# Moving a sigmoid and a gated product from Pool to one vector operation

### What does this kernel compute?

```python
k = jnp.exp(jnp.minimum(xk @ tm_Wk, K_CLAMP))
v = xv @ tm_Wv
r = xr @ tm_Wr
kv = k * v
...
def step(carry, inp):
    sk, skv = carry
    kt, kvt = inp
    out = (first * kt + sk, first * kvt + skv)
    return ((kt + decay * sk, kvt + decay * skv), out)
...
wk, wkv = _wkv(k, kv, decay, first)
rwkv = jax.nn.sigmoid(r) * (wkv / (wk + K_EPS))
x = x + rwkv @ tm_Wo
```

### What does the change do?

The sigmoid (L411) and the product (L422) leave Pool. In their place the vector engine computes (tanh + 1) times the numerator in one operation per chunk, which is twice the gated numerator; the denominator, still on Pool, is doubled to match by a second operation in the same instruction.

```diff
                 def denominator(c):
                     pool.wait_ge(d_wk.handle, d_wk.at(b, c + 1))
                     fence(pool)
-                    pool.tensor_scalar(tile[11 + c % 2][:], tile[11 + c % 2][:], K_EPS, None, ALU.add).then_inc(d_den.handle, 1)
+                    pool.tensor_scalar(tile[11 + c % 2][:], tile[11 + c % 2][:], K_EPS, 2.0, ALU.add, ALU.mult).then_inc(d_den.handle, 1)
...
-                def sigmoid(c):
-                    pool.wait_ge(d_act.handle, d_act.at(b, UC + c + 1))
-                    fence(pool)
-                    pool.tensor_scalar(tile[13 + c][:], tile[13 + c][:], 0.5, 0.5, ALU.mult, ALU.add).then_inc(d_sgm.handle, 1)
-                def gate_sum(c):
-                    pool.wait_ge(d_sgm.handle, d_sgm.at(b, c + 1))
-                    pool.wait_ge(d_sums.handle, d_sums.at(b, c + 1))
-                    pool.tensor_tensor(tile[13 + c][:], tile[13 + c][:], tile[9 + c % 2][:], ALU.mult)\
-                        .then_inc(d_gated.handle, 1)
...
+                def gate(c):
+                    kv = tile[9 + c % 2][:]
+                    dve.wait_ge(d_act.handle, d_act.at(b, UC + c + 1))
+                    dve.wait_ge(d_sums.handle, d_sums.at(b, c + 1))
+                    dve.scalar_tensor_tensor(out=tile[13 + c][:], in0=tile[13 + c][:], scalar=1.0, in1=kv,
+                                             op0=ALU.add, op1=ALU.mult).then_inc(d_gated.handle, 1)
...
                 slot(13)
+                given(b, gate, 0)
                 given(b, inverse, 0, 0)
...
                 given(b, present, 2)
+                given(b, gate, 1)
                 given(b, inverse, 1, 0)
...
                 given(b, present, 3)
+                given(b, gate, 2)
                 given(b, inverse, 2, 0)
...
                 slots(21, 23)
+                given(b, gate, 3)
                 given(b, inverse, 3, 0)
```

More of the change, by code:

```diff
@@ L218, in build @@
         d_kr, d_v, d_act, d_kv, d_rw, d_o, d_x1 = sem("d_kr", 2 * UC), sem("d_v", UC), sem("d_act", 2 * UC), sem("d_kv", UC), sem("d_rw", UC), sem("d_o"), sem("d_x1")
-        d_clip, d_sgm, d_sums, d_wk, d_den = (sem(n, UC) for n in ("d_clip", "d_sgm", "d_sums", "d_wk", "d_den"))
+        d_clip, d_sums, d_wk, d_den = (sem(n, UC) for n in ("d_clip", "d_sums", "d_wk", "d_den"))
         d_gated = sem("d_gated", UC)
@@ L474, in pool_d @@
                 given(b, denominator, 0)
-                given(b, sigmoid, 0)
-                given(b, sigmoid, 1)
                 slots(11, 13)
@@ L479, in pool_d @@
                 given(a, channel_rstd, "ffn1")
-                given(b, gate_sum, 0)
                 slot(13)
@@ L483, in pool_d @@
                 slot(14)
-                given(b, gate_sum, 1)
-                given(b, sigmoid, 2)
                 slot(15)
@@ L489, in pool_d @@
                 given(b, quotient, 1)
-                given(b, gate_sum, 2)
-                given(b, sigmoid, 3)
                 slots(17, 19)
                 given(b, denominator, 3)
-                given(b, gate_sum, 3)
                 slots(19, 22)
```

### What does the profiler show before the change?

How to read it: one execution, slowest core, us unless ns; L and a number is a source line. 1 busy time by engine, 2 the same in 40 slices (tenths; PEclk the granted TensorE clock), 3 DMA queues, 4 the chain that set the end, 5 groups by cost and what they waited for, 6 DMA issues and landing times.

```text
span 1507.3 us, 21550 instructions
## 1 busy us (share of the span) xinstructions
PE 1188.7 (79%) x6720; PEld 898.2 (60%) x6720; DVE 1006.4 (67%) x2545; ACT 497.2 (33%) x910; POOL 504.4 (33%) x457
## 2 busy tenths in 40 slices
PE   3575989989999889898855288677868867785987
PEld 3353777757676767676643266556656655664776
DVE  5345675656565756666786969778795977869432
ACT  2112333331414141322312153343525334352443
POOL 2203011111202020301444445555564565546222
PEclk8665999999999999999998599898979989898999
DMA  3511000000000000000010000000000000000000
GB/s 116 173 35 26 1 10 1 6 4 0 9 0 9 0 9 0 0 0 1 1 42 1 14 1 1 8 1 8 0 0 7 0 7 0 7 0 0 7 8 8
DMA packets 31197, 19.49 MB, mean 13 GB/s; under 512 B 22321, under 2 KB 27057, under 8 KB 30641
## 3 DMA queue, kind: packets, MB, share of 16 engines
q1 hardware_dynamic: 31152, 18.94, 4.3%
HBM read 14.22 MB, written 4.72 MB: 13 GB/s over the span
## 4 chain that ended last, share of the span: by engine, by line
PE 23%; DVE 20%; issue 6%; ACT 3%; POOL 1%; DVEq 0%; ACTq 0%; POOLq 0%
PE bank L1145 23%; DVE tile L822 5%; DVE SKP L802 2%; DVE CN L539 2%; DVE hidden L613 2%; DVE tile L815 2%; ACT SCALED L998 1%; ACT acted L984 1%; DVE CX L839 1%; DVE ST L526 1%; PE bank L1150 1%; DVE tile L799 1%; POOL tile L429 1%; DVE tile L813 0%; DVE WLOW L757 0%
## 5 line engine op out<-in xcount | busy, mean ns | idle before, releaser
L1145 PE MATMUL bank<-WD,hidden 128*128 128x128 f32 x2176 | 284.2, 286 | 73.7 <-DVE hidden L613 73.7
L613 DVE TENSOR_TENSOR hidden<-acted,bank 128x512 f32<-128x512 f32 x272 | 183.8, 678 | 232.7 <-ACT acted L984 172.8
L1145 PEld LDWEIGHTS bank<-WD,hidden 128*128 128x128 f32 x2176 | 273.4, 201 | 93.9 <-issue 68.4
L984 ACT ACTIVATE acted<-bank 128x512 f32<-128x512 f32 x272 | 163.2, 600 | 453.8 <-PE bank L1145 444.8
L1145 PE MATMUL bank<-XHIGH,WLOW 128*128 128x512 f32 x544 | 261.4, 481 | 37.3 <-DVE hidden L613 22.4
L1145 PE MATMUL bank<-XLOW,WHIGH 128*128 128x512 f32 x544 | 222.7, 409 | 0.0
L1145 PE MATMUL bank<-XHIGH,WHIGH 128*128 128x512 f32 x544 | 222.2, 408 | 0.0
L1145 PE MATMUL bank<-tile,W 128*128 128x512 f32 (+3 forms) x352 | 160.5, 658 | 25.5 <-DVE tile L787 11.6
L1145 PEld LDWEIGHTS bank<-XHIGH,WLOW 128*128 128x128 f32 x544 | 107.2, 197 | 104.4 <-ACT acted L984 36.4
L368 POOL TENSOR_TENSOR VE<-MV,CON 128x4 f32<-128x4 f32 (+1 forms) x48 | 10.3, 215 | 440.4 <-DVE MV L531 440.4
L998 ACT ACTIVATE SCALED<-bank,CW 128x128 f32<-128x128 f32 x256 | 73.0, 368 | 192.9 <-PE bank L1145 192.9
(11 more groups left out here) (166 smaller groups left out, 1610.2 us busy)
## 6 DMA issues: line engine op xcount, KB each, us to landing
h_scratch<-HS SPq DMA_DIRECT2D x8, 320.0 KB, 2.5
HS<-h_scratch SPq DMA_DIRECT2D x32, 80.0 KB, 2.6
hidden<-in_moe SPq DMA_DIRECT2D x9, 256.0 KB, 4.3
acted<-in_moe SPq DMA_DIRECT2D x8, 256.0 KB, 2.8
out<-X SPq DMA_DIRECT2D x8, 256.0 KB, 2.1
W<-in_attn SPq DMA_DIRECT2D x1, 1600.0 KB, 10.1
X<-in_x SPq DMA_DIRECT2D x1, 1280.0 KB, 9.5
WD<-in_moe SPq DMA_DIRECT2D x1, 1156.0 KB, 7.0
```

The costliest lines, as they stand in the source:

```text
L613: dve.tensor_tensor(hidden[e % 2][c][:], acted[c][:], ps[U[key][c]][:], ALU.mult).then_inc(hid.handle, 1)
L984: act.activation(acted[c][:], ps[G][:], func).then_inc(act_done.handle, 1)
L1145: ins = pe.matmul(dst, lhsT, rhs, start=i == 0, stop=i == len(pairs) - 1)
```

### How long did it take before?

| what | before |
|---|---|
| time, median of 3 runs | 1514.75 us (1513.29 to 1515.18) |
| span of the profiled execution | 1507.3 us |
| TensorE matmul busy | 1188.7 us (79%) |
| vector engine busy | 1006.4 us (67%), 2545 instructions |
| ScalarE busy | 497.2 us (33%) |
| Pool busy | 504.4 us (33%), 457 instructions |
| chain that ended last | PE 23%, DVE 20%, issue 6%, ACT 3%, POOL 1% |

### What happened to the run time?

New time over old: 1.0076, so slower.

The kernel became slower: 1522.81 us (median of 15 runs, 1513.37 to 1531.99) against 1511.71 us (15 runs, 1508.28 to 1515.18), a ratio of 1.0076 with a 95% interval of 1.006 to 1.0091. The profiled execution has a span of 1521.0 us against 1507.3 us.

What follows compares the result with a forecast made beforehand. The prediction took the vector engine to bound the kernel where the change acts. About 3.5 us added against 2.6 us removed made net 0.9 us a batch, 7 us over eight batches: 1522 us, range 1505 to 1538 us.

Steps and rivals of the forecast that it cites:

- What was added: Vector engine, per batch: four operations of the numerator's form, 0.75 us each, 3.0 us; 5.7 us if two wait; likeliest 3.5 us.
- a reason for so short a wait: Pool's denominator: with two factors it may run like the sigmoid's 0.62 us, making the wait a few tenths.
- the feared 1.35 us each: Two new operations right behind the numerator: their cost if they wait for the rest of Pool's denominator, 5.7 us in all.
- What was removed: Per batch: eight Pool operations and part of the vector engine's delays beside them, 2 to 3 us, say 2.6 us.
- the pieces: Four normalizing operations on the vector engine, 4.16 us beside Pool against 1.11 us elsewhere: one to two us expected back.
- the last chunk's numerator: Vector engine, 1.75 us beside Pool's addition instead of 0.75 us: nearly all of 1.0 us back if the addition moves up.
- The prediction's 7 us: Whole kernel: net 0.9 us a batch slower, over eight batches, giving 1522 us.
- The faster way that the prediction named: Pieces back to 1.1 us, free port: 4.0 us off against 3.0 us on, 1507 us; faster by over 0.2%: 0.27.

### Why was the prediction right?

**The main cause.** The kernel became slower, by 11.1 us, because the four new operations stand in the stretch that the vector engine bounds, and cost more there than Pool's relief gives back. This was shown by taking them out: with each cut to one of its 512 columns (the gating of the other 511 left out), and everything else of the change left in, the kernel took 1509.84 us, 0.9992 of the time before the change, against 1522.81 us with them whole. Adding four such operations to the kernel before, with Pool's work kept, made it 29.9 us slower.

**The direction and the path.** The prediction said that the vector engine bounds the stretch, so that an operation moved to it lengthens the step, and that Pool's lighter load helps only where Pool was holding the vector engine up. Both held. Pool lost 101.5 us of busy time; in one step of the software pipeline, which holds one batch's time mixing and takes 88.5 us in the mean, this was worth 2.1 us on the vector engine.

**The number.** That 1522 us was forecast and 1522.81 us measured is partly luck. The forecast added 7 us to 1514.75 us, the median of three runs; fifteen runs put the kernel before at 1511.71 us, so the change cost 11.1 us. From either starting point the result stays in the range of 1505 to 1538 us.

**What was added.** The prediction took 3.0 to 5.7 us per batch, 3.5 us likeliest; in the steady steps it is 0.60 + 1.02 + 1.02 + 0.55 = 3.19 us, each from the operation's start to the next start. Two of the four stand right behind the numerator and wait for Pool's denominator, as was feared, but only for 0.4 us each. The prediction had named a reason for so short a wait, that a denominator with two factors runs shorter. It does, 0.94 us instead of 1.83 us, but that is not the reason: where four such operations were added to the kernel before, whose denominator still lasts 1.83 us, those right behind the numerator also cost 1.02 us. So the feared 1.35 us each would not have come with the old denominator either; this size was right for a reason that does not hold. That the wait is for Pool and not for the operation's own work is seen with one column: it held the engine for 0.49 us in that place and 0.07 us behind a hidden product. Nor is it a wait for the numerator's result: in one place of the changed kernel's trace the new operation went ahead of Pool right behind its numerator and cost 0.60 us, while the denominator lasted 1.55 us. The two engines taking turns is also what the Trainium skill says, in "SBUF — State Buffer", section "Who interferes with whom": a vector instruction with two SBUF inputs contends with a Pool instruction that reads SBUF. The traces agree: the hidden product, with one input in PSUM, took 0.62 to 0.69 us throughout, while the numerator, with both in SBUF, took 1.75 us beside Pool's addition and 0.75 us without it.

**What was removed.** The prediction expected 2.6 us back per batch: 1 to 2 us in four short operations that normalize the experts' input, the pieces, and nearly all of 1.0 us in the last chunk's numerator. The pieces gave back 1.39 us (4.08 to 2.69 us), the numerator 1.00 us, the operation ahead of it 0.18 us and the last pair of scans 0.10 us. What was not foreseen is that Pool's addition, no longer behind two sigmoids, moved up beside an earlier pair of scans, which went from 2.87 to 3.45 us. Net relief: 2.67 - 0.58 = 2.09 us. So the vector engine's account is 3.19 - 2.09 = 1.1 us a step, where the prediction had 0.9 us.

**The account fits the other kernels.** The stretch that the vector engine bounds, from the channel mixing's sigmoid sum to the last hidden product, is the same to 0.02 us in several steps of each trace, and these steps can be compared. With filler, matrix products on TensorE whose results are unused and which are to keep its clock up, added to both kernels, the stretch took 44.63 us after the change and 43.52 us before it, 1.1 us apart. With filler and the new operations cut to one column, which still cost 1.05 us a step, it took 42.51 us, 1.0 us less than before the change, where the account has 2.09 - 1.05 = 1.04 us. With four such operations added to the kernel before, without filler, it took 47.19 us against 43.97 us, 3.2 us more.

**What the prediction left out: TensorE's clock.** A full step took 1.66 us more in the mean (90.17 against 88.51 us), not 1.1 us. In the steady step before, the low level (a granted clock of 0.50, 1.2 GHz) fell in the middle of the stretch that the vector engine bounds, on products that it then waited for; after the change the products there ran at the high level (1.00, 2.4 GHz), which gave 0.52 us back (3.14 to 2.62 us from the scans to the next hidden product). In exchange the low level fell on TensorE's own stretches: in one step the eight products of the channel mixing took 5.40 instead of 3.80 us, in the next the stretch behind the last hidden product took 22.87 us, 1.2 us more than before the change. The profiled executions differ by 13.7 us: 2.7 us had gathered by the first full step, 6 x 1.66 = 10.0 us came in the six full steps, and the rest behind them. The prediction's 7 us was this without the clock and without the surplus of the first steps; the 11.1 us of the medians lie between these 7 us and the 13.7 us of the profiled executions.

**The clock is not the main cause, but it decides what a gain is worth.** With the filler products keeping TensorE busier in three waits of each full step, in both kernels, the channel mixing's products ran at the high level in all of these steps, and the distance did not shrink: 1.0037 / 0.9961 = 1.0076, uncertain by about 0.003, where it was 1.0076 without filler. In the kernel with one-column operations and no filler the stretch that the vector engine bounds was 1.5 us shorter than before the change, and the kernel no faster: four of its six full steps ran the channel mixing's products at the low level and lost 1.6 us there, and the last stretch of a step was 0.5 us longer in the mean (22.02 against 21.53 us). With filler in both, the one-column kernel was 7.4 us faster than the kernel before; that is Pool's relief less the 1.05 us a step that the cut operations still cost. The faster way that the prediction named, the pieces back to 1.1 us and no waits for Pool, did not happen: a quotient and an addition on Pool still stood beside the pieces.

**What stays open.** Why the low level falls on the channel mixing's products in one step and not in the next, behind the same wait of 1.87 us, was not shown; nor how much of the 11.1 us is the clock's, since the filler did not keep the clock up everywhere (the last stretch of a step still ran at 0.85 to 0.92 in the filled changed kernel). Why the wait behind the numerator is 0.4 us whatever the denominator's length, and why Pool gave way in that one place, was not shown either.

### What carries over to other kernels?

Before work is moved from an idle engine to a busy one to use fewer operations, price it start to start in the stretch that the busy engine bounds, and set against it only those delays of the busy engine that end because of the move; here 101.5 us of Pool's time were worth 2.1 us a step. Where two engines take turns on SBUF, look at what runs just ahead of a new operation: right behind the numerator, beside which Pool's denominator had just started, it cost 1.02 us, and behind a hidden product or half a reciprocal, which came in between, 0.55 to 0.60 us. An operation that an experiment shrinks to one column still waits its turn, so read its price in the trace before calling its removal complete. When a stretch gets shorter and the kernel does not, look at the granted clock of the stretches bound by TensorE before you doubt the gain.

### What did the runs show of the hardware?

Pool's fp32 128x512 denominator took 1.83 us with one operation in the instruction and 0.94 us with two (add, then multiply), of which some 0.5 us each time are the vector engine's numerator that it starts beside; the clip, also with one operation, took 1.50 us in both kernels. Whether the second operation itself is what makes it shorter was not taken apart. The vector engine's operation behind that numerator waited 0.42 us with either form (1.02 against 0.60 us). Where it went first, the denominator lasted 1.55 us instead of 0.94 us, longer by just the operation's 0.60 us.

Pool's addition and the vector engine's scans slow each other: beside each other a pair of scans took 3.49 us and the addition 2.18 us, where they took 2.34 us and 1.28 us apart.

Executions of the changed kernel spread more widely than those of the kernel before, 1513.37 to 1531.99 us against 1508.28 to 1515.18 us, and the spread goes with the mean granted clock: 0.910 in the shortest and 0.892 in the longest. Which of the two causes the other was not tested.
